# Graph stage: finishing a group before making the one two further on

## What was changed

In the loop of `ahead`, each round finishes group g first and makes group g+2 behind it. The two groups made ahead of the loop stay. The sequence on each engine becomes make 0, make 1, finish 0, make 2, finish 1, make 3 and so on, where it was make 0, make 1, make 2, finish 0, make 3, finish 1. It holds for the three engines that call the helper: VectorE (columns, add), ScalarE (rows, out) and GpSimd (weigh, add). TensorE's order and the loads' are as before.

```diff
             for g in range(AHEAD):
                 make(g)
             for g in range(NG):
+                finish(g)
                 if g + AHEAD < NG:
                     make(g + AHEAD)
-                finish(g)
```

## The program it belongs to

```python
eb = edge_attr @ We + be
attn = attn.at[b_idx, loc_src, loc_dst].add(eb)          # the edge bias
...
summed = jax.ops.segment_sum(x[src], dst, num_segments=x.shape[0])
deg = jax.ops.segment_sum(jnp.ones_like(dst, dtype=x.dtype), dst, num_segments=x.shape[0])
neighbor_mean = summed / jnp.maximum(deg, 1.0)[:, None]
```

## The kernel as it stood

| | us |
|---|---|
| median of three runs (2722.73 to 2725.15) | 2725.0 |
| profiled execution | 2724.32 |
| its span in the profile | 2722.3 |
| the graph stage within the span, about | 474 to 789 |
| VectorE busy in the whole span | 1642.8 |
| ScalarE busy in the whole span | 1132.9 |
| GpSimd busy in the whole span | 1004.6 |
| TensorE matmuls busy in the whole span | 2262.4 |

### Its profile

One profiled execution on the slowest core, in us unless ns is written; L12 is line 12 of the kernel. 1 busy time (PEld: TensorE's weight loads), 2 busy tenths in 40 slices (PEclk: granted clock), 3 DMA queues, 4 the chain that ended last, 5 costly groups with the idle time before them and its releaser, 6 DMA issues. The chain is left out here.

```text
span 2722.3 us, 42477 instructions
## 1 busy us (share of the span) xinstructions
PE 2262.4 (83%) x14219; PEld 1874.2 (69%) x14219; DVE 1642.8 (60%) x2876; ACT 1132.9 (42%) x2452; POOL 1004.6 (37%) x1124
## 2 busy tenths in 40 slices
PE   5698886877749848999999949899898887797885
PEld 4697775555538627999999838688796576586771
DVE  6544556999967634666666557566212485545775
ACT  3211213999953315666666512111222221424650
POOL 0676775666643212332222232000000064304655
PEclk9899988999988978999999979899799888898995
DMA  7211555211134232414225133110210110213646
GB/s 241 81 52 36 202 168 194 79 52 55 48 153 150 87 120 63 154 58 150 82 84 204 51 133 100 48 52 23 82 32 1 39 47 16 101 32 108 193 139 193
DMA packets 114204, 265.76 MB, mean 98 GB/s; under 512 B 37176, under 2 KB 46136, under 8 KB 111104
## 3 DMA queue, kind: packets, MB, share of 16 engines
q1 hardware_dynamic: 76544, 171.09, 18.3%
q0 software_dynamic: 37232, 90.62, 10.9%
q10 hardware_dynamic: 272, 2.10, 0.2%
HBM read 253.30 MB, written 89.06 MB: 126 GB/s over the span
## 5 line engine op out<-in xcount | busy, mean ns | idle before, releaser
L2934 POOL DMA_INDIRECT rec_dram<-rec,rec_place x256 | 272.4, 1064 | 86.7 <-issue 80.4
L1978 PE MATMUL expertsA__psH<-expertsA__xh,expertsA__w1h 128*128 128x256 f32 x736 | 208.2, 283 | 9.5 <-DVE expertsA__w1l L1918 7.1
L1978 PE MATMUL expertsA__psH<-expertsA__xl,expertsA__w1h 128*128 128x256 f32 x736 | 207.2, 282 | 0.0
L1978 PE MATMUL expertsA__psH<-expertsA__xh,expertsA__w1l 128*128 128x256 f32 x736 | 207.2, 281 | 0.0
L881 PE MATMUL graph_psA<-graph_cols,graph_row 128*128 128x512 f16 x384 | 118.0, 389 | 87.2 <-DVE graph_cols L836 68.3
L836 DVE TENSOR_SCALAR graph_cols<-graph_number,graph_rec 128x512 f16<-128x512 f16 x384 | 161.6, 451 | 0.0
L1990 PE MATMUL expertsA__psY<-expertsA__w2h,expertsA__hh 128*128 128x512 f32 x368 | 147.9, 402 | 5.9 <-issue 5.9
L1978 PEld LDWEIGHTS expertsA__psH<-expertsA__xh,expertsA__w1h 128*128 128x128 f32 x736 | 139.7, 190 | 11.1 <-issue 7.3
L1990 PE MATMUL expertsA__psY<-expertsA__w2h,expertsA__hl 128*128 128x512 f32 x368 | 146.0, 397 | 0.0
L1990 PE MATMUL expertsA__psY<-expertsA__w2l,expertsA__hh 128*128 128x512 f32 x368 | 145.9, 396 | 0.0
L770 POOL TENSOR_TENSOR graph_bias<-graph_hot,graph_rec 128x256 f32<-128x256 f16 x192 | 123.3, 643 | 60.6 <-DVE graph_hot L832 60.6
(11 more groups left out here) (658 smaller groups left out, 7183.3 us busy)
## 6 DMA issues: line engine op xcount, KB each, us to landing
ys_dram<-expertsA__y SPq DMA_DIRECT2D x23, 512.0 KB, 2.8
ys_dram<-expertsB__y SPq DMA_DIRECT2D x23, 512.0 KB, 2.9
nmean_adj<-adj_dram SPq DMA_DIRECT2D x16, 512.0 KB, 3.6
av_dram<-aproj_av SPq DMA_DIRECT2D x8, 528.0 KB, 3.1
attn_v<-av_dram SPq DMA_DIRECT2D x8, 528.0 KB, 5.6
sort_owner<-key_dram SPq DMA_DIRECT2D x2, 2048.0 KB, 17.6
X<-in_x SPq DMA_DIRECT2D x1, 4096.0 KB, 33.3
rec_dram<-rec,rec_place POOLq DMA_INDIRECT x256
```

The source lines that it names most:

```text
L1978: mm = pe.matmul(psH[(u * FC + f) % RING][:, 0:BLK], a[:, c, n], b[:, c], start=(c + k == 0), stop=(c == DC - 1 and k == 2))
L2934: pool.indirect_dma_start(out=G.rec_dram, out_offset=bass.IndirectOffsetOnAxis(ap=G.rec_place[:, j:j + 1], axis=0), in_=G.rec[:, j], in_of ...
```

## On the chip

The kernel now needs 0.6% more time.

The changed kernel takes 2742.28 us (median of four runs, 2740.67 to 2744.88) where the kernel before takes 2725.07: 17.2 us more, a ratio of 1.006 with a 95% interval of 1.0046 to 1.0073. The profiled execution took 2742.15 us, its span is 2740.1 us.

A forecast was written before the change was run, and what follows sets the result against it. VectorE, busy 313.25 of the stage's 315 us, was taken as the bound. Waits of 3 to 13 us, with 2 us added for mixed-product groups, gave about 9 us slower: 2734 us, range 2722 to 2748.

The forecast's parts named there:

- the main mechanism: Graph stage, VectorE: columns made one group less ahead, so an addition stands second, not third, and waits some 0.1 us for TensorE.
- The wait: VectorE's additions in the graph stage: one or two waits of 0.05 to 0.15 us per four-group batch, 3 to 13 us.
- longer VectorE instructions: Graph stage: the lengthening of VectorE's column instructions (451 ns mean against 0.3 us for quick ones) should stay; no added time.
- The 2 us for the mixed product: Groups with the mixed product's extra matmuls reach TensorE later, can wait up to 0.5 us, mostly hidden; 2 us added.
- The slot: Second addition behind VectorE's quick columns waits some 0.1 us; around stretched columns or extra batch work results come 0.2 to 0.9 us early.
- GpSimd keeps its places in time: Graph stage: GpSimd's additions, like ScalarE's copies, keep their times, so the lengthening of VectorE's columns stays.
- the strongest way to the other side: GpSimd's work shifts off VectorE's columns; some 9 of roughly 45 us lengthening go, about 2719 us; faster by over 0.2%: 0.12.

## Looking back

### Why the prediction held, and which of its steps did not

**The direction and the main mechanism were right.** The prediction was 2734 us, 2722 to 2748, with slower the likeliest; measured were 2742.28. It said that VectorE, busy nearly all of the graph stage, makes its columns one group less ahead, so that its addition comes second instead of third behind the group's own columns and waits for TensorE. That is the main cause, and the runs show it. In the following the length of the stage is that from VectorE's first addition to its last; it grew from 310.2 to 329.3 us. With only the release of the addition moved, from the group's last psB matmul to the psA matmuls that it reads, the changed kernel falls from 2742.3 to 2719.5 us and its stage from 329.3 to 305.2 us. The same move in the old order leaves the stage where it was (310.5 beside 310.2 us), though that kernel took 5.2 us less outside it, for a reason not found. And VectorE's order turned round alone makes the stage 323.4 us, 312.1 with the earlier release.

**The size was met with some luck.** The forecast of 9 us stands against 17.2. The wait alone was forecast too small, and a second cost, some 6 us of longer VectorE instructions, was put at nothing; the result still lies within the range because the range reached 14 us beyond the forecast.

**The wait was sized too small.** The prediction counted one or two waits of 0.05 to 0.15 us in each of 48 batches of four groups and gave 3 to 13 us (its own factors give 2.4 to 14.4), and 9 in all with 2 us for the groups that carry the mixed product's matmuls. By the trace the step from columns to addition costs 13.0 us more than before. One wait in a batch was the right count; it costs 0.24 us, 11.3 of the 13.0 us. Two things were left out. An addition that waits starts 0.145 us after the end of the last matmul, as the trace has these ends (0.145 or 0.146 in 47 of the 48 first groups of a batch), where the sum allowed next to nothing. And an addition that waits loses its lead: others start 0.07 us before the columns ahead of them end. The 2 us for the mixed product were not seen: outside the first groups of a batch, and after the start of the stage, the additions idle for 1.1 us in all.

**The slot was another one.** The prediction read from the old timeline that the wait would fall on columns that follow quickly, with the batch's extra work well covered. With VectorE alone turned round this is so: the third group of each batch has 137 ns of idle time on average. With all three engines turned round it is the first group, with 165 ns from the second batch on. There GpSimd idles while VectorE makes the columns just before that addition, and these take 0.60 us for the pair where in the kernel before that pair took about 1.2.

**The step that failed: that GpSimd keeps its places in time, so that the lengthening of the columns stays.** The prediction said this of GpSimd's additions, and with it that VectorE's columns stay as much stretched as before. GpSimd doesn't keep its places. Its idle time before the bias tiles falls from 60.6 to 10.1 us and that before its additions rises from 47.1 to 114.1. The lengthening moved with it: over the four groups of a batch a column took 342, 616, 491 and 354 ns in the mean before and 378, 347, 558 and 550 in the changed kernel. That the sum over all columns changed little (161.6 to 164.6 us) was therefore luck. GpSimd's order turned round alone makes the kernel faster, 2713.3 us beside 2723.6, and the stage 302.6 us instead of 310.2. This is what the prediction had named as the strongest way to the other side (GpSimd's work shifts off VectorE's columns, about 9 us).

The gain did not come in the changed kernel. The likely reason is that the wait ties both engines to one event: VectorE's addition and, through ScalarE's copy, GpSimd's addition start from the same last psB matmul. In the first groups of the batches GpSimd's next bias tile thus starts 0.83 us after VectorE's addition (0.829 to 0.833 us in eight of ten batches), in the middle of the next columns. With the addition released by psA this distance spreads from 0.83 to 1.41 us, again in eight of ten batches, and the columns fall to 156.2 us. That the fixed distance is what keeps the columns long fits these numbers; no run changed it by itself.

VectorE's half of the change alone costs 13.2 us of the stage and GpSimd's half alone saves 7.6, yet together they make not 5.6 but 19.1. Of the 13.5 us between, 7.6 are the saving that didn't come, and of the other 5.9 about 1 is a later start of the additions (it costs 13.0 us with all three engines turned round and 11.8 with VectorE alone) and the rest are VectorE's longer instructions. How these 5.9 us are shared between ScalarE's order and the tie between the engines was not separated further.

**How the two engines disturb each other** can be read from where VectorE's columns end. In the changed kernel the column pair that starts at 707.24 us and takes 1.04 ends at 708.28, 0.14 us after the end of GpSimd's bias tile (707.47 with 0.67 us). In the kernel before, it is the same with these two rows, 0.15 us apart at their ends:

```profile
704.25 1.20 DVE L836 TENSOR_SCALAR graph_cols<-graph_number,graph_rec 128x512 f16<-128x512 f16 x2
...
704.63 0.67 POOL L770 TENSOR_TENSOR graph_bias<-graph_hot,graph_rec 128x256 f32<-128x256 f16 x1
```

It holds for all of them. In the changed kernel 193 of the 384 columns take over 400 ns, 574 in the mean, and each of these ends 0.146 to 0.153 us after the end of a GpSimd instruction; the other 191 take 341 ns in the mean. In the kernel before it is 143 columns with 637 ns, at 0.147 to 0.158 us, and 341 ns for the others. The Trainium skill, "SBUF — State Buffer", section "Who interferes with whom", says that VectorE and GpSimd share a port pair and that for instructions in a two-port mode "Whoever issues first gets the shared pair for the whole instruction"; the ends of these columns agree with it.

### What to carry to other kernels

Before a loop's order of finishing and making is turned round, count the lookahead that is left and what the finishing step waits for: on an engine that is busy all the time, a wait of 0.16 us per batch of four groups and the leads lost with it made most of the 13 us that the later start of the additions cost here. Release a consumer by the instruction that it reads from, not by the last of its group; in the new order that one semaphore made 22.8 us of difference, while in the old order, where the addition hardly waited, it left the stage as it was. And try such a change on each engine by itself, since one half may pay and the other eat it: GpSimd's alone was 10 us faster than the kernel before, all three together 17 us slower.

### What the runs showed of the hardware that was not expected

Where VectorE and GpSimd get into each other's way, the order of the work decides which of them pays. With GpSimd alone turned round, VectorE's columns fell from 451 to 431 ns and its 128-wide one-hot rows from 521 to 423 ns in the mean, while GpSimd's additions went from 477 to 554 ns: VectorE bounds the stage, and GpSimd still idled for 79 us before these additions, so the stage became 7.6 us shorter. A copy of four numbers on VectorE took 153 ns in the mean before and 321 ns in that kernel, so small instructions are hit as well. And the earlier signal in the old order left the graph stage unchanged while the kernel took 5.2 us less; no cause was found.
